# Scores in three visits of three, three and two pairs, and the second layer done half by half in one bank

## What was changed

A third pair buffer, `TRIO[2]`, is laid over two of the banks that hold values and layers; for that, banks B and C change places. The pairs are done in visits of three, three and two instead of four visits of two, with one `values` in the second visit and two, one behind the other, in the third. The second layer is done for one half of the rows through all eight tiles and then for the other, both in bank C, instead of both halves tile by tile in C and D; the first half is added by VectorE before the second begins. So 24 second-layer matmuls stand ahead of the first pair, where there were 36. In the first chunk the wait for the second chunk's `q_lo` and the ten filler transposes now stand ahead of the third pair. VectorE splits the last hidden tiles before it takes the statistics of the next chunk. One first-layer tile instead of two stands ahead of the second chunk's pairs.

```diff
--- before.py
+++ after.py
@@ -137,8 +137,10 @@
         ps = es.enter_context(nc.psum_tensor("ps", [P, 8, 512], F32))
         PAIR = [ps[:, 0:2, :], ps[:, 2:4, :]]
-        BANK = {"A": ps[:, 4, :], "B": ps[:, 5, :], "C": ps[:, 6, :], "D": ps[:, 7, :]}
+        BANK = {"A": ps[:, 4, :], "C": ps[:, 5, :], "B": ps[:, 6, :], "D": ps[:, 7, :]}
         AB, CD = "AB", "CD"
+
+        TRIO = [PAIR[0], PAIR[1], ps[:, 6:8, :]]
         CD_BANKS = [BANK["C"], BANK["D"]]
         TURNED = [PAIR[0][:, 0, :], PAIR[1][:, 0, :]]
@@ -181,6 +183,10 @@
                               ).then_inc(S[loaded], 16)
         SECOND = (0, 1)
+
+        def up_bank(c, f):
+
+            return BANK["CD" [f % 2]] if first(c) else BANK["DC" [f % 2]]
         def second(c):
@@ -452,7 +458,7 @@
                     act.wait_ge(S["st_ps"], upto(core, NP, g + 1))
                     if g >= PTR:
                         act.wait_ge(S["pv_ps"], upto(core, QT, (g - PTR) // 2 + 1))
-                    act.activation(probs[0:NK, g % PTR, :, :], PAIR[g % 2][0:NK], ACT.Exp, scale=SCALE
+                    act.activation(probs[0:NK, g % PTR, :, :], TRIO[g % 3][0:NK], ACT.Exp, scale=SCALE
                                    ).then_inc(S["exp_ready"], 1)
                     if second(nxt) and g == 1:
                         queries_hi(nxt, CD_BANKS)
@@ -470,7 +476,7 @@
                                 act.wait_ge(S["h_lo_ready"], upto(step(up, -1), FT // 2, FT // 2))
                         act.wait_ge(S["h_ps"], upto(up, FT, f + 1))
-                        act.activation(h_full[:, f, :], BANK[CD[f % 2]], ACT.Silu,
+                        act.activation(h_full[:, f, :], up_bank(up, f), ACT.Silu,
                                        bias=par[:, B1 + f:B1 + f + 1]).then_inc(S["h_full_ready"], 1)
                 if front is not None and not second(front):
@@ -603,27 +609,33 @@
                         dve.tensor_copy(o_raw[:, j, :], BANK[AB[j % 2]]).then_inc(S["o_raw_ready"], 1)
             def part1(core, down, nxt):
-                if nxt is not None and not second(nxt):
-                    stats_of(nxt)
                 if down is not None:
                     split_h(down, 3)
                 if nxt is not None and not second(nxt):
-                    mean_var(nxt)
+                    stats_of(nxt)
+
                 if second(nxt):
                     for t in range(KT):
                         queries_lo(nxt, CD_BANKS, t)
+                def finish(s):
+                    if down is not None:
+                        _, u = down
+                        if s == 0:
+                            dve.wait_ge(S["x2b_ready"], upto(down, 1, 1))
+                        dve.wait_ge(S["y_ps"], upto(down, 2, s + 1))
+                        y = x2[u][:, 2 * s:2 * s + 2, :]
+                        bank = BANK["C" if core is not None else CD[s]]
+                        dve.tensor_tensor(y, bank.rearrange("p (q d) -> p q d", q=2), y, ALU.add
+                                          ).then_inc(S["y_ready"], 1)
+
+                finish(0)
+                if nxt is not None and not second(nxt):
+                    mean_var(nxt)
                 save_o(core, 0)
                 if nxt is not None and not second(nxt):
                     normalise(nxt)
                 save_o(core, 1)
-                if down is not None:
-                    _, u = down
-                    dve.wait_ge(S["x2b_ready"], upto(down, 1, 1))
-                    for s in range(2):
-                        dve.wait_ge(S["y_ps"], upto(down, 2, s + 1))
-                        y = x2[u][:, 2 * s:2 * s + 2, :]
-                        dve.tensor_tensor(y, BANK[CD[s]].rearrange("p (q d) -> p q d", q=2), y, ALU.add
-                                          ).then_inc(S["y_ready"], 1)
+                finish(1)
             def part2(tail, front, up, new_batch):
                 def maxima(place):
@@ -798,10 +810,10 @@
                 if f >= 2:
                     pe.wait_ge(S["h_full_ready"], upto(c, FT, f - 1))
                 elif not first(c):
-                    pe.wait_ge(S["y_ready"], upto(step(c, -1), 2, f + 1))
+                    pe.wait_ge(S["y_ready"], upto(step(c, -1), 2, 2))
                 for n, (w, a) in enumerate(SPLITS):
                     for k in range(KT):
-                        last = pe.matmul(BANK[CD[f % 2]], w1[w][:, k, f * P:(f + 1) * P], x2t[a][:, k, :],
+                        last = pe.matmul(up_bank(c, f), w1[w][:, k, f * P:(f + 1) * P], x2t[a][:, k, :],
                                          start=(n == 0 and k == 0), stop=(n == 2 and k == KT - 1))
                 last.then_inc(S["h_ps"], 1)
@@ -813,7 +825,7 @@
                     pe.wait_ge(S["x2_lo_ready"], upto(step(core, -1), KT, KT))
                 if j >= 2:
                     pe.wait_ge(S["o_raw_ready"], upto(core, QT, j - 1))
-                pe.wait_ge(S["exp_ready"], upto(core, NP, 2 * j + 2))
+                pe.wait_ge(S["exp_ready"], upto(core, NP, 6 if j == 1 else 2 * j + 2))
                 for n in range(4):
                     last = pe.matmul(BANK[AB[j % 2]][32 * n:32 * n + 32, :],
                                      v_ones[:, 4 * j + n, :, :].rearrange("k e d -> k (e d)"),
@@ -822,33 +834,36 @@
                 last.then_inc(S["pv_ps"], 1)
             def part1(core, down, nxt):
-                def down_tile(f, halves=(0, 1)):
-
+                def down_tile(s, f):
                     if down is None:
                         return
-                    for s in halves:
-                        if f == 0:
-
-                            pe.wait_ge(S["h_full_ready"], upto(down, FT, FT if len(halves) == 2 else FT - 1 + s))
-                            if first(down):
-                                pe.wait_ge(S["w2_lo_ready"], 1)
-                        if f % 2 == 0:
-                            pe.wait_ge(S["h_lo_ready"], upto(down, FT // 2, f // 2 + 1))
-                        for q in range(2):
-                            for n, (a, w) in enumerate(SPLITS):
-                                last = pe.matmul(BANK[CD[s]][:, q * D:(q + 1) * D],
-                                                 h[a][:, f, (2 * s + q) * P:(2 * s + q + 1) * P], w2[w][:, f, :],
-                                                 start=(f == 0 and q == 0 and n == 0), stop=(f == FT - 1 and n == 2),
-                                                 skip_group_check=True)
-                        if f == FT - 1:
-                            last.then_inc(S["y_ps"], 1)
+                    if s == 0 and f == 0:
+
+                        pe.wait_ge(S["h_full_ready"], upto(down, FT, FT))
+                        if first(down):
+                            pe.wait_ge(S["w2_lo_ready"], 1)
+                    if s == 0 and f % 2 == 0:
+                        pe.wait_ge(S["h_lo_ready"], upto(down, FT // 2, f // 2 + 1))
+                    if s == 1 and f == 0 and core is not None:
+                        pe.wait_ge(S["y_ready"], upto(down, 2, 1))
+                    for q in range(2):
+                        for n, (a, w) in enumerate(SPLITS):
+                            last = pe.matmul(BANK["C" if core is not None else CD[s]][:, q * D:(q + 1) * D],
+                                             h[a][:, f, (2 * s + q) * P:(2 * s + q + 1) * P], w2[w][:, f, :],
+                                             start=(f == 0 and q == 0 and n == 0), stop=(f == FT - 1 and n == 2),
+                                             skip_group_check=True)
+                    if f == FT - 1:
+                        last.then_inc(S["y_ps"], 1)
+
+                def down_tiles(s, *fs):
+                    for f in fs:
+                        down_tile(s, f)
                 if core is None:
                     for s in range(2):
-                        for f in range(FT):
-                            down_tile(f, (s,))
+                        down_tiles(s, *range(FT))
                     return
                 def pair_scores(g):
@@ -857,43 +872,47 @@
                         pe.wait_ge(S["q_stack_loaded"], upto(core, Q_DMAS * 16, Q_DMAS * 16))
                         if core[1] == 0:
                             pe.wait_ge(S["k_stack_ready"], core[0] + 1)
-                    if g >= 2:
-                        pe.wait_ge(S["exp_ready"], upto(core, NP, g - 1))
+                    if g == 2 and not first(core):
+
+                        pe.wait_ge(S["x2_lo_ready"], upto(step(core, -1), KT, KT))
+                    if g >= 3:
+                        pe.wait_ge(S["exp_ready"], upto(core, NP, g - 2))
                     for e in range(2):
                         half = slice(HALF * e, HALF * e + HALF)
-                        last = pe.matmul(PAIR[g % 2][0:NK, e, :], k_stack[half, g, :], q_stack[half, g, :],
+                        last = pe.matmul(TRIO[g % 3][0:NK, e, :], k_stack[half, g, :], q_stack[half, g, :],
```

(39 more changed lines are left out.)

## The computation

```python
q = layernorm(q_x, ln_q_g, ln_q_b) @ Wq.T
kv = layernorm(kv_x, ln_kv_g, ln_kv_b) @ Wkv.T
q = q.reshape(B, Nq, H, HD).transpose(0, 2, 1, 3)
kv = kv.reshape(B, Nk, 2, H, HD).transpose(2, 0, 3, 1, 4)
k, v = (kv[0], kv[1])
attn = jnp.einsum('bhqd,bhkd->bhqk', q, k) * scale
attn = jax.nn.softmax(attn, axis=-1)
out = jnp.einsum('bhqk,bhkd->bhqd', attn, v)
out = out.transpose(0, 2, 1, 3).reshape(B, Nq, D)
x = q_x + out @ Wo.T + bo
h = jax.nn.silu(x @ W1.T + b1)
x = x + h @ W2.T + b2
```

## Baseline

| | |
|---|---|
| median of 3 runs | 385.47 us (384.71 to 388.18) |
| profiled execution | 385.33 us, span 383.6 us |
| PE (TensorE matmul) busy | 366.9 us, 96% |
| DVE (VectorE) busy | 258.2 us, 67% |
| ACT (ScalarE) busy | 171.7 us, 45% |
| POOL (GpSimd) busy | 80.9 us, 21% |
| chain that ended last | PE 82%, DVE 7%, ACT 4%, DMA 3% |
| granted TensorE clock, whole span | 0.996 |

### Profiler output for the unedited kernel

The page is one execution under the profiler, slowest core; times in us unless marked ns, Lnnn a source line. Parts: engine busy times, 40 slices in busy tenths (PEclk is TensorE's granted clock), DMA queues, the critical chain, the costliest instruction groups (busy, mean ns, idle before and its releaser), DMA issues.

```text
span 383.6 us, 6252 instructions
## 1 busy us (share of the span) xinstructions
PE 366.9 (96%) x2422; PEld 287.4 (75%) x2422; DVE 258.2 (67%) x443; ACT 171.7 (45%) x224; POOL 80.9 (21%) x71
## 2 busy tenths in 40 slices
PE   7988976899999999999999999999999999999996
PEld 6754564388868986788768885788758985789896
DVE  4982583688847886588857885688847891764351
ACT  3566313843555345644545255544455255431220
POOL 7579003500330024200320025101220020002000
PEclk9999998999999999999999999999999999999999
DMA  7772423035201630143201720143111520100101
GB/s 265 273 205 48 101 64 82 3 82 138 27 2 56 168 82 2 56 100 119 27 12 48 211 30 0 55 119 107 22 54 24 144 27 2 55 2 0 56 0 56
DMA packets 19365, 28.06 MB, mean 73 GB/s; under 512 B 2395, under 2 KB 11407, under 8 KB 19087
## 3 DMA queue, kind: packets, MB, share of 16 engines
q1 hardware_dynamic: 18048, 25.75, 25.4%
q10 hardware_dynamic: 1039, 1.37, 1.0%
q0 software_dynamic: 256, 0.63, 0.6%
HBM read 7.93 MB, written 4.19 MB: 32 GB/s over the span
## 4 chain that ended last, share of the span: by engine, by line
PE 82%; DVE 7%; ACT 4%; DMA 3%; SPq 2%; issue 1%; POOL 0%; ACTq 0%; POOLq 0%
PE ps L840 23%; PE ps L804 23%; PE ps L818 8%; PE ps L693 8%; PE ps L954 6%; PE ps L719 5%; PE ps L864 5%; PE ps L733 3%; DMA q_stack<-neg_max_t 2%; SPq L256 2%; ACT probs L455 2%; DVE xt_lo L659 1%; DMA o_raw<-in_ctx 1%; DVE neg_max L541 1%; DVE x2t_lo L685 1%
## 5 line engine op out<-in xcount | busy, mean ns | idle before, releaser
L455 ACT ACTIVATE probs<-ps 77x1024 f32<-77x1024 f32 x64 | 61.6, 1018 | 53.1 <-PE ps L864 53.0
L473 ACT ACTIVATE h_full<-ps,par 128x512 f32<-128x512 f32 x64 | 44.0, 689 | 83.7 <-PE ps L804 83.7
L840 PE MATMUL ps<-w_hi,h_hi 128*128 128x256 f32 x256 | 75.2, 294 | 0.1
L840 PE MATMUL ps<-w_hi,h_lo 128*128 128x256 f32 x256 | 72.1, 282 | 0.0
L840 PE MATMUL ps<-w_lo,h_hi 128*128 128x256 f32 x256 | 72.0, 281 | 0.0
L372 POOL TENSOR_TENSOR x<-x,b_row 128x1024 f32<-128x1024 f32 x8 | 20.4, 2553 | 210.8 <-PE ps L693 210.8
L840 PEld LDWEIGHTS ps<-w_hi,h_hi 128*128 128x128 f32 x256 | 48.2, 188 | 17.8 <-issue 17.5
L541 DVE TENSOR_REDUCE neg_max<-ps 128x8 fp32r<-128x616 f32 x64 | 48.0, 793 | 8.2 <-PE ps L733 8.1
L596 DVE TENSOR_TENSOR h_lo<-h_full,h_hi 128x1024 fp32r<-128x1024 f32 x32 | 51.7, 1615 | 1.1
L840 PEld LDWEIGHTS ps<-w_lo,h_hi 128*128 128x128 f32 x256 | 48.2, 188 | 0.0
L840 PEld LDWEIGHTS ps<-w_hi,h_lo 128*128 128x128 f32 x256 | 48.2, 188 | 0.0
(11 more groups left out here) (91 smaller groups left out, 532.9 us busy)
## 6 DMA issues: line engine op xcount, KB each, us to landing
q_stack<-qt_hi SPq DMA_DIRECT2D x64, 128.0 KB, 2.6
x<-in_x SPq DMA_DIRECT2D x8, 512.0 KB, 3.9
q_stack<-qt_lo SPq DMA_DIRECT2D x32, 128.0 KB, 2.6
out<-x SPq DMA_DIRECT2D x7, 512.0 KB, 2.8
q_stack<-neg_max_t SPq DMA_DIRECT2D x8, 256.0 KB, 4.3
h_full<-in_w1T SPq DMA_DIRECT2D x1, 1024.0 KB, 7.4
h_full<-in_w2T SPq DMA_DIRECT2D x1, 1024.0 KB, 9.3
probs<-in_wkvT ACTq DMA_DIRECT2D x1, 512.0 KB, 5.8
```

The costliest lines, as they stand in the source:

```text
L455: act.activation(probs[0:NK, g % PTR, :, :], PAIR[g % 2][0:NK], ACT.Exp, scale=SCALE).then_inc(S["exp_ready"], 1)
L473: act.activation(h_full[:, f, :], BANK[CD[f % 2]], ACT.Silu, bias=par[:, B1 + f:B1 + f + 1]).then_inc(S["h_full_ready"], 1)
L840: last = pe.matmul(BANK[CD[s]][:, q * D:(q + 1) * D], h[a][:, f, (2 * s + q) * P:(2 * s + q + 1) * P], w2[w][:, f, :], start=(f == 0 and q ...
```

## Forecast, written ahead of the run

TensorE, busy 96% of the span, was taken as the bound. 385.5 + 6.3 (six chunks) + 2.5 (first chunk) = 394.3 us, stated as 393.5 because some delay would vanish in later waits; range 389.5 to 397.5 us.

## On the chip

Change in run time: +5.5%.

| | before | changed |
|---|---|---|
| median | 385.09 us (384.34 to 388.18, 4 runs) | 407.10 us (405.45 to 408.51, 4 runs) |
| ratio | | 1.0554, 95% interval 1.0483 to 1.0625 |
| profiled execution, span | 385.33 us, 383.6 us | 408.51 us, 406.8 us |
| granted TensorE clock, whole span | 0.996 | 0.962 |
| PE busy | 366.9 us (96%) | 376.8 us (93%) |

The kernel became 22.0 us slower, and the prediction had 393.5 us. PE is busy for 10 us more although its instructions are the same in number, 2422. The page's slices of the changed kernel say why: each digit is a fortieth of the span, 10.2 us, and PEclk is the granted clock in tenths of full speed.

A forecast was written before the change was run, and what follows sets the result against it.

The forecast's parts named there:

- its first reason: Six chunks with a second layer: only 24 matmuls ahead of the first pair, so TensorE waits 1.4 us for the q_stack DMA.
- a term sized at 2.5 us: First chunk: third pair waits for q_lo and ten filler transposes, fourth and sixth buffers are released later; 2.5 us lost.
- nothing in the second chunk: Second chunk: no loss counted, as it has one first-layer tile fewer ahead of it.
- Its start for the third pair's exponential: First chunk: this exponential starts near 38.5 us rather than 36.22, behind q_lo and ten filler transposes.
- a loss of 1.55: Each of six second-layer chunks: 1.4 us wait for the DMA plus 0.1 to 0.2 us for x2t_lo.
- a gain of 0.5: Each of six second-layer chunks: one visit fewer saves about 0.2 us re-entry, merged third pair and values another 0.3 us.
- the third pair's wait for x2t_lo: First visit of each second-layer chunk: the third pair waits for x2t_lo, 0.1 to 0.2 us more.

## Afterwards

### Why the prediction was wrong

**The direction and its first reason were right.** The prediction said that the wait for a DMA would show. Before, 36 second-layer matmuls (4.27 us) stood ahead of the first pair and just covered the DMA of the negated maxima, 4.43 us behind the copy; with 24 of them TensorE waits. The prediction said 1.4 us in each of six chunks; the changed kernel's trace has six waits, 8.3 us in all. With that cover alone reduced in the kernel before, from 36 matmuls to 24, it took 393.09 us against 385.35.

**The main cause was a term sized at 2.5 us that is 11.5: new waits and a low TensorE clock in the two first chunks.** They have no second layer to do beside their attention. With these two put back into the order of before, and all else as changed, the kernel took 395.6 us instead of 407.1. The step that failed is "2.5 us there and nothing in the second chunk": it counted waits for the first chunk and no change of TensorE's clock for either. Compared trace with trace, the second chunk's first tile starts 7.3 us later (66.76 us against 59.48) and the second layer's first matmul 11.75 us later. With the second chunk alone put back the kernel took 398.97 us, 8.1 less than the changed one, which leaves 3.4 for the first. The two splits differ because low clocks come and go with the execution: in the trace of that kernel the first chunk's last values started 2.2 us sooner than in the changed kernel's by the same code.

- *First chunk.* The wait for the second chunk's q_lo, moved ahead of the third pair, leaves TensorE idle for 3.98 us. The granted clock then goes from 1.00 to 0.50, that is from 2.4 to 1.2 GHz, and the last values start 7.3 us late. With 36 filler transposes in that wait the clock stayed at 1.00 and they started 3.6 us sooner: half of the delay is the clock. The other half, 3.7 us, is the waits that the prediction had at 2.5. Its start for the third pair's exponential, 38.5 us, was right at the full clock (38.73 with the filler); in the changed kernel it was 40.19. The clock's half varies: from the first pair to the last values it is 14.2 us with the filler, 17.8 in the changed kernel, and 15.3, 15.6 and 16.5 in three other kernels with the same code and no filler there. The Trainium skill, "TensorE: Matmul & The Clock Gate", section "HAM oscillation — how this bites in real kernels", tells of a kernel whose wait for data between bursts of matmuls sends the clock back to half, so that the next burst starts cold; here the trace agrees, with 3.98 us idle and eight value matmuls at 1.93 us instead of 1.06.
- *Second chunk.* The prediction put nothing here, for the reason that one first-layer tile fewer stands ahead of the pairs. But these pairs also wait for the DMA of the negated maxima: in the run with fillers in both chunks, with one tile ahead at the full clock, TensorE waited 1.49 us for it, so the second tile had been free. And moving that one tile, with all else in this chunk as before, made the kernel 407.12 instead of 398.97 us. The trace shows the way: a clock of 0.66, 0.50 and 0.50 in the stretches from 72 to 84 us, where it was 1.00 with both tiles ahead, and value groups of 1.94 us. The two profiled executions are 9.1 us apart: 5.7 in the second chunk, 2.0 in a longer low clock of the first and 1.5 in a low clock of the last chunk, in both of which the code was the same.
- *The low clock's own price.* One execution gives it. With both chunks put back, four executions took 394.9 to 396.3 us and the profiled one 399.6, with the clock at 0.50 from 68 to 76 us although the order was that of before. From the second chunk's first tile to the next chunk's query projection it took 20.7 us (59.16 to 79.88), against 16.0 at the full clock (64.55 to 80.57, in the kernel with the second chunk alone put back). So the clock alone costs 4.7 us there; the changed kernel takes 22.1 (66.76 to 88.84), 1.4 more.
- *What stays open.* Why the clock falls so regularly with the changed order (whole-span clock 0.962 to 0.973 in its four executions) is not shown. With the second chunk in the order of before, both tiles ahead, one execution of four and one of five took 3 to 5 us more than the others, at a whole-span clock of 0.978 and 0.979; with one tile moved all four had 0.961 to 0.969. With filler in both chunks the whole-span clock was 0.986 to 0.990 and the kernel still took 405.36 us, but the clock was 0.72 and 0.85 in the stretches from 68 to 76 us, and the fillers delayed the first values by 2.3 us. With the tile's work put back as a dummy and the values still held back, the clock fell all the same, and it took 409.95 us, with the dummy's own work in it. So the tile moved alone is enough to lose the time, and the held values, as far as this one run shows, are too.

**The steady chunks were a little undersized.** Predicted was 1.05 us a chunk, a loss of 1.55 less a gain of 0.5; measured was (220.08 - 213.57) / 5 = 1.3. The wait of 1.4 us was right. The gain was not all there: two merged groups of values take 1.85 us where two single ones take 2 x 1.0, and one re-entry into the second layer (0.2 us) is saved. And the third pair's wait for x2t_lo costs 0.3 us (1.22 against 0.93 for three pairs), not 0.1 to 0.2.

**The end was left out.** From the second layer's first matmul in the last chunk on, the changed kernel needs 4.9 us more, and only 1.3 of it is the chunk's share. Its chain there (start us, us, what):

```profile
333.34 4.57 PE ps L852 x24
...
378.79 0.70 DVE x L628
...
391.06 0.69 ACT h_full L479
```

The 24 matmuls take 4.57 us where they take 3.11 in other chunks, with the clock at 0.50 from 334 to 336 us, after a wait of 1.34 us for the DMA: 1.5 us. That part belongs to this execution: in the same place the same code took 3.10 us in the kernels with the second chunk put back and with fillers in both chunks, at a clock of 1.00. Then the last first layer waits for all of the second layer's sums (0.9 us, `y_ready` 2 for tile 0 as well), and the last second layer for all eight tiles (0.8 us, where half by half it had waited for seven). I had not read the last phases of the diff against the chain.

**The range** was 389.5 to 397.5 us. It was built around waits. Without the first-chunk term the prediction's sum is 385.5 + 6.3 = 391.8 us, and the kernel with the two chunks put back took 395.6: the steady chunks and the end were 3.8 us too low, and the two chunks 9.0 (2.5 against 11.5). Only the second carries the time out of the range.

### What to carry to other kernels

Before work ahead of a wait is moved, find the transfer that it covers, in every phase and not only in the steady loop: here 12 matmuls in the loop and one tile in the second chunk were the cover of the same DMA; moving the 12 cost 1.4 us each time, and moving the tile 8.15 us in all, clock included. In stretches where another engine sets the pace, price a new idle time of TensorE twice: behind 3.98 us of waiting, what then ran at half clock cost from 1.1 to 3.6 us more, by the execution. And a saving in the loop that pays 0.2 to 0.5 us a turn has to be set against prologue and end, where the same edit acts without the work that hides it.

### What the runs showed of the hardware that I had not expected

- A busy TensorE may stay at half clock. In the run with both chunks back, PE was busy for 4.00 of 4 us in two successive stretches (68 to 76 us), with scores, values and transposes, and the clock was 0.50 in both. It was back at 1.00 from 80 us, when the query projection ran.
- Where the clock falls is partly chance. In the run with both chunks back the profiled execution took 399.6 us at a clock of 0.979, the other four 394.9 to 396.3 at 0.990 to 0.996; of 21 runs of the kernel before beside the experiments, four took 388 us or more, at 0.978 to 0.982.
- Holding the clock in one place does not hold it in the next. Filling the first chunk's wait kept it at 1.00 there and gained 3.6 us; the clock was then at 0.50 from 64 to 80 us in the second chunk, and the median was 0.9 us below the changed kernel's.
- Equal waits do not cost equally: six waits of 1.4 us for the same DMA in the changed kernel, and only after the last did 24 matmuls take 4.57 instead of 3.1 us; in the run with the second chunk back the last wait had no such sequel (3.10 us).
